# First choices of the experts written into the output, second choices added to it

## The diff under test

The token's own part is no longer computed and stored in the token pass. Its scale and shift as a function of the scaled row are put beside the weights in two more columns of the row that is scattered (rows of 261 words instead of 259). For a tile of first choices ScalarE rebuilds the own part from the loaded row into `s_u`, VectorE adds the weighted expert output to it, and GpSimd writes the rows to the output with an indirect DMA that does not accumulate. Second choices are added as before. Every row has exactly one first choice, so every row of the output is written. The waits for the token pass's stores are gone; the scatter of a batch waits for the two new columns.

```diff
--- before.py
+++ after.py
@@ -53,7 +53,7 @@
 PAD_DST = 8191
 EPS = 1e-5
 NE = 8
-XW = C + 3
+XW = C + 5
 BATCH = (8, 8, 8, 7, 6, 5, 4, 3)
 NBT = len(BATCH)
 BFIRST = tuple(sum(BATCH[:b]) for b in range(NBT))
@@ -103,7 +103,7 @@
                 "f2_o_mm f2_x2 f2_st f2_ag f2_var f2_rstd f2_xn f2_t f2_xnt f2_z_mm f2_z f2_keep",
                 "kv_k_mm kv_v_mm kv_sqk kv_sqv kv_v kv_ss kv_v1 kv_pv kv_root kv_inv kv_n1 kv_n2 kv_n3 kv_krs kv_kn "
                 "kv_dots_mm kq_mm kq_add",
-                "c_st c_ag c_x34 c_x4 c_x4_t c_x4t c_r_mm c_r c_var c_rstd c_small"):
+                "c_st c_ag c_x4 c_x4_t c_x4t c_r_mm c_r c_var c_rstd c_small"):
             for n_, step_ in enumerate(steps.split()):
                 take_turns(f"tile_step_{n_}", step_, NT)
         for s in range(2):
@@ -149,8 +149,6 @@
                 ("early_c", "kmax_mm", 0, "r_rank_mm"), ("early_d", "negmax", 0, "r_tiles"), ("early_e", "zerob", 1, "r_count_mm")):
             take_turns(lane, first, count_)
             take_turns(lane, then_, 0)
-        for j, lane in enumerate(("load_0", "load_1", "store_c_0", "store_c_1")):
-            take_turns(lane, f"s_out{j}", 0)
         for step_ in ("g0", "g1"):
             for h in range(RS):
                 take_turns(f"rows{h}", f"{step_}_rows{h}", 16 * GRP * len(range(h, G, RS)))
@@ -476,7 +474,7 @@
         c_veps = ar.take(NT)
         c_rstd = ar.take(NT)
         c_shift = ar.take(NT)
-        c_both = ar.take(NT)
+        c_inv = ar.take(NT)
         posf = ar.take(BMAX * 2).rearrange("p (t k) -> p t k", k=2)
         pos = ar.take(NT * 2, I32).rearrange("p (t k) -> p t k", k=2)
         after_c = ar.at
@@ -511,7 +509,7 @@
         b2_b = ar.take(8 * C).rearrange("p (e n) -> p e n", e=8)
         zero_t = ar.take(XW)
         s_x = [ar.take(XW) for _ in range(SPB)]
-        c_x34 = [ar.take(C) for _ in range(8)]
+        s_u = [ar.take(C) for _ in range(4)]
         ar = Arena(s_at)
         s_t = [ar.take(C) for _ in range(4)]
         s_y = [ar.take(C) for _ in range(4)]
@@ -841,9 +839,7 @@
                     first = (k * RH + NE * CAPT + j) * P
                     sp.dma_start(xs_d[first:first + P, :], zero_t).then_inc(sem(f"x4_zero{k}"), 16)
             for t in range(NT):
-                sp.wait_ge(*upto("c_x34", t + 1))
-                r = rows_of(t)
-                sp.dma_start(out[t * P:t * P + r, :], c_x34[t % 8][0:r, :]).then_inc(sem(f"s_out{t % 8}"), 16)
+                sp.wait_ge(*upto("c_x4", t + 1))
                 if t % 5 == 2 and t // 5 < NE:
                     sp.dma_start(w1_sb[:, t // 5, :, :], w1[t // 5, :, :].rearrange("(k p) n -> p k n", p=P)).then_inc(sem("w_moe_in"), 16)
                 if t % 5 == 4 and t // 5 < NE:
@@ -963,7 +959,9 @@
             def give(t):
 
                 if t in BFIRST:
-                    pool.wait_ge(*upto("r_pos", BFIRST.index(t) + 1))
+                    b_ = BFIRST.index(t)
+                    pool.wait_ge(*upto("c_back", 2 * (QUAD_OF[BFIRST[b_] + BATCH[b_] - 1] + 1)))
+                    pool.wait_ge(*upto("r_pos", b_ + 1))
                 scatter(t, 0)
 
             given, waiting = 0, []
@@ -982,6 +980,12 @@
             for t in range(given, NT):
                 give(t)
 
+            def write_out(h):
+
+                pool.indirect_dma_start(
+                    out=out[:, :], out_offset=bass.IndirectOffsetOnAxis(ap=s_x[h].bitcast(I32)[:, C:C + 1], axis=0),
+                    in_=s_y[h % 4], in_offset=None, bounds_check=N - 1, oob_is_err=False).then_inc(sem(f"s_yout{h % 4}"), 16)
+
             def add_out(h):
 
                 pool.indirect_dma_start(
@@ -991,11 +995,9 @@
 
             for t in range(SPB):
                 scatter(t, 1)
-            for j in range(8):
-                pool.wait_ge(*upto(f"s_out{j}", 16 * len(range(j, NT, 8))))
             for q in range(NSH):
                 pool.wait_ge(*upto("s_y", q + 1))
-                add_out(q % SPB)
+                write_out(q % SPB)
                 if q + SPB < NT:
                     scatter(q + SPB, 1)
             for j in range(4):
@@ -1219,11 +1221,7 @@
                 return
             for _, (ta, tb, tc), u in first_tiles():
                 if ta is not None:
-                    act.wait_ge(*upto("c_small", 2 * (QUAD_OF[ta] + 1)))
-                    if due(ta - 7):
-                        act.wait_ge(*upto(f"s_out{ta % 8}", 16 * (ta // 8)))
-                    act.activation(c_x34[ta % 8], acc[:, ta, :], ACT.Identity, scale=c_both[:, ta:ta + 1], bias=c_shift[:, ta:ta + 1]).then_inc(sem("c_x34"), 1)
-                    act.wait_ge(*upto("c_x34", ta + 1))
+                    act.wait_ge(*upto("c_small", QUAD_OF[ta] + 1))
                     act.activation(acc[:, ta, :], acc[:, ta, :], ACT.Identity, scale=c_rstd[:, ta:ta + 1], bias=c_shift[:, ta:ta + 1]).then_inc(sem("c_x4"), 1)
                 if tb is not None:
                     act.wait_ge(*upto("c_x4_t", tb + 1))
@@ -1256,6 +1254,11 @@
                     act.activation(s_w1[h % 4], own, ACT.Copy).then_inc(sem("s_w1"), 1)
                     if due(q):
                         activate(q - 1, (h + SPB - 1) % SPB, ex[h])
+                    if k == 0:
+                        act.wait_ge(*upto(f"s_in{h}", 16 * (i + 1)))
+                        if due(q - 3):
+                            act.wait_ge(*upto("s_y", q - 3))
+                        act.activation(s_u[h % 4], s_x[h][:, 0:C], ACT.Identity, scale=s_x[h][:, C + 3:C + 4], bias=s_x[h][:, C + 4:C + 5]).then_inc(sem("s_u"), 1)
             activate(NST - 1, SPB - 1, windows(act, NST + 1, 1, tile_exp, NE - 1)[0])
             phase_end(act)
 
@@ -1944,7 +1947,10 @@
                         sl = slice(QFIRST[q], QFIRST[q] + QUAD[q])
                         dve.wait_ge(*upto("c_rstd", q + 1))
                         dve.scalar_tensor_tensor(c_shift[:, sl], c_mv[:, sl, 0], -1.0, c_rstd[:, sl], ALU.mult, ALU.mult).then_inc(sem("c_small"), 1)
-                        dve.tensor_tensor(c_both[:, sl], c_rstd[:, sl], rdeg[:, sl], ALU.add).then_inc(sem("c_small"), 1)
+                        dve.tensor_tensor(acc_rows[:, sl, C + 4], c_mv[:, sl, 0], rdeg[:, sl], ALU.mult).then_inc(sem("c_back"), 1)
+                        chain(dve.reciprocal(c_inv[:, sl], c_rstd[:, sl]))
+                        chain(dve.tensor_tensor(c_inv[:, sl], c_inv[:, sl], rdeg[:, sl], ALU.mult))
+                        dve.tensor_scalar(acc_rows[:, sl, C + 3], c_inv[:, sl], 1.0, None, ALU.add).then_inc(sem("c_back"), 1)
                 if t is not None:
                     q = QUAD_OF[t]
                     dve.bn_stats(c_stats[t % 2], acc[:, t, :]).then_inc(sem("c_st"), 1)
@@ -1975,7 +1981,11 @@
                 dve.wait_ge(*upto("s_t", q + 1))
                 if due(q - 3):
                     dve.wait_ge(*upto(f"s_yout{h % 4}", 16 * ((q - h % 4) // 4)))
-                dve.tensor_scalar(s_y[h % 4], s_t[h % 4], s_x[h][:, C + 1 + k:C + 2 + k], None, ALU.mult).then_inc(sem("s_y"), 1)
+                if k == 0:
+                    dve.wait_ge(*upto("s_u", q + 1))
+                    dve.scalar_tensor_tensor(s_y[h % 4], s_t[h % 4], s_x[h][:, C + 1:C + 2], s_u[h % 4], ALU.mult, ALU.add).then_inc(sem("s_y"), 1)
+                else:
+                    dve.tensor_scalar(s_y[h % 4], s_t[h % 4], s_x[h][:, C + 2:C + 3], None, ALU.mult).then_inc(sem("s_y"), 1)
 
             dve.wait_ge(*upto("w_moe_in", 16 * (2 + 2 * NE)))
             dve.wait_ge(*upto("r_tiles", 3))
```

## The computation

```python
# x: (6250, 256), after layer 1's graph and mixer parts
tokens = _layernorm(x)
probs = softmax(tokens @ router_w.T)
rw, re = top_k(probs, 2)
rw = rw / rw.sum(-1)
out = tokens
for e in range(8):
    h = gelu(tokens @ w1[e] + b1[e], approximate=False)
    y = h @ w2[e] + b2[e]
    out = out + combine[:, e:e + 1] * y      # combine holds rw at re, 0 elsewhere
return x + out
```

## Baseline

| | |
|---|---|
| median of 3 runs | 5434.48 us (5433.63 to 5435.35) |
| profiled execution, its own time | 5435.07 us |
| its span | 5433.3 us |
| PE busy | 3995.7 us (74%) |
| POOL busy | 3376.6 us (62%) |
| DVE busy | 2561.7 us (47%) |
| ACT busy | 1642.8 us (30%) |
| accumulating stores to the output (L987), x112 | 175.4 us busy on POOL, 1566 ns mean |

### One profiled run, no edit

One profiled execution on the slowest core, in us unless ns is written; L12 is line 12 of the kernel. 1 busy time (PEld: TensorE's weight loads), 2 busy tenths in 40 slices (PEclk: granted clock), 3 DMA queues, 4 the chain that ended last, 5 costly groups with the idle time before them and its releaser, 6 DMA issues.

```text
span 5433.3 us, 94896 instructions
## 1 busy us (share of the span) xinstructions
PE 3995.7 (74%) x18384; PEld 2852.2 (52%) x18385; DVE 2561.7 (47%) x8043; ACT 1642.8 (30%) x3940; POOL 3376.6 (62%) x3577
## 2 busy tenths in 40 slices
PE   4999677777767777775989667677766666666678
PEld 2444456555655555554557445455544444444557
DVE  6888556666655566664874322222211111111535
ACT  0222122222200000000223444445444444444534
POOL 0000677777777777776101577777777777776577
PEclk8999888899899898887999898999888888887599
DMA  2333454555555555554214433333333333334566
GB/s 80 144 137 144 135 138 140 141 142 140 144 152 158 154 161 159 160 154 128 76 65 152 128 112 112 112 111 113 112 112 112 113 113 113 112 109 119 155 120 106
DMA packets 399085, 691.23 MB, mean 127 GB/s; under 512 B 96624, under 2 KB 275616, under 8 KB 392020
## 3 DMA queue, kind: packets, MB, share of 16 engines
q0 software_dynamic: 171360, 435.98, 29.2%
q10 hardware_dynamic: 135244, 125.67, 7.9%
q1 hardware_dynamic: 92392, 128.55, 7.6%
HBM read 559.36 MB, written 130.78 MB: 127 GB/s over the span
## 4 chain that ended last, share of the span: by engine, by line
POOL 47%; issue 25%; PE 19%; DMA 5%; DVE 2%; ACT 1%; SPq 1%; POOLq 1%; ACTq 0%; DVEq 0%
POOL arena L713 46%; PE bank L2093 7%; DMA arena<-y_table,arena 2%; PE bank L2260 2%; PE bank L2310 2%; PE bank L2251 2%; PE bank L2004 1%; PE bank L2449 1%; DMA out_x<-arena 1%; PE bank L2417 1%; PE bank L2458 1%; PE bank L2322 1%; POOL out_x L987 1%; PE bank L2072 0%; PE bank L2241 0%
## 5 line engine op out<-in xcount | busy, mean ns | idle before, releaser
L2110 PE MATMUL bank<-arena 128*128 x7040 | 2073.7, 448 | 1098.5 <-SPq L533 888.8
L2110 PEld LDWEIGHTS bank<-arena 128*128 128x128 f32 x7040 | 1496.7, 221 | 1554.5 <-issue 1328.9
L713 POOL DMA_INDIRECT arena<-y_table,arena x1564 | 1496.7, 957 | 495.5 <-issue 463.8
L713 POOL DMA_INDIRECT arena<-z_table,arena x1564 | 1483.7, 949 | 493.0 <-issue 472.0
L1485 DVE TENSOR_TENSOR acc<-acc,bank 128x256 f32 x880 | 367.0, 417 | 1229.1 <-PE bank L2110 1211.0
L1180 ACT ACTIVATE arena<-iota,dl_t 128x128 f32<-128x128 f32 x1768 | 558.6, 387 | 272.6 <-PE bank L2378 267.1
L1529 DVE TENSOR_SCALAR arena<-iota,dl_t,arena 128x128 f32<-128x128 f32 x1764 | 498.4, 358 | 61.2 <-DVE arena L1524 33.3
L1184 ACT ACTIVATE arena<-arena,ones 128x512 f32<-128x512 f32 x442 | 318.9, 721 | 313.8 <-PE bank L2110 275.9
L2093 PE MATMUL bank<-arena 128*128 128x512 f32 x784 | 383.7, 612 | 40.5 <-ACT arena L1033 40.5
L917 POOL TENSOR_TENSOR arena<-arena,mhalf 128x1 f32<-128x1 f32 x49 | 27.3, 557 | 497.6 <-DVE arena L1415 497.6
L1500 DVE TENSOR_SCALAR arena<-arena,node_at 128x512 bf16<-128x512 uint16 x443 | 167.4, 378 | 325.2 <-DMA arena<-dst_rows 312.8
(11 more groups left out here) (397 smaller groups left out, 4981.3 us busy)
## 6 DMA issues: line engine op xcount, KB each, us to landing
arena<-dst_rows ACTq DMA_DIRECT2D x444, 128.0 KB
y_table<-arena SPq DMA_DIRECT2D x49, 1024.0 KB, 4.3
arena<-xn_t ACTq DMA_DIRECT2D x196, 128.0 KB
arena<-y_table,arena POOLq DMA_INDIRECT x1564
arena<-z_table,arena POOLq DMA_INDIRECT x1564
arena<-xn_by_expert SPq DMA_DIRECT2D x112, 129.5 KB, 2.5
xn_t<-arena ACTq DMA_DIRECT2D x98, 128.0 KB, 3.3
slice_weights_t<-arena ACTq DMA_DIRECT2D x49, 256.0 KB, 2.0
```

Source lines behind the costliest of these rows:

```text
L713: pool.indirect_dma_start(out=ring[:, at_:at_ + C], out_offset=None, in_=table, in_offset=bass.IndirectOffsetOnAxis(ap=idx_s[:, k:k + 1], ...
L2110: last = mm(bank[h % 2][:, 0:C], lhs[:, j, :], rows_, start=j == 0, stop=j == GRP - 1)
```

## Expected

GpSimd's issue of indirect DMAs was taken to pace the first 56 expert tiles. 5434.5 - 25 (cheaper stores) + 1.5 (ScalarE in the last 15 tiles) = 5411 us, range 5402 to 5437.

## Measured

The edit hardly moved the run time (-0.49%).

The changed kernel takes 5406.6 us (median of 5 runs, 5403.34 to 5410.29) where the kernel before takes 5433.79 us (5 runs): 27.2 us less, a ratio of 0.9951 with a 95% interval of 0.9936 to 0.9965.

What follows compares the result with a forecast made beforehand.

Steps and rivals of the forecast that it cites:

- GpSimd paces the first choices' tiles at 3.16 us, and would at 2.56 us after the change: First 56 expert tiles: accumulating store 1.58 us, scatter 0.98 us, 0.30 us before each; 2.56 us still exceeds TensorE's pace.
- The accumulation and not the bounds check makes the store dearer: First-pass stores: accumulation costs the extra 0.60 us, better than even odds; if the bounds check does, time stays near 5434 us.
- 41 x 0.60 = 25 us: First pass, the 41 tiles with a scatter beside them: each plain store saves GpSimd 0.60 us, 25 us gained.
- 1 to 2 us lost in the last 15 tiles: First pass's last 15 tiles, without scatters: ScalarE's added 0.59 us activation nears TensorE's pace, costing 1 to 2 us.
- The token pass gives little: Token pass: TensorE and ScalarE loop at about 2.02 us a step; ScalarE's dropped 0.59 us and the 49 stores lie in waiting.
- The reload of ScalarE's table: First pass: activation and Gelu share no table, two 1.28 us loads a tile, 4.4 us a tile, 5522 us; slower 0.07.

## Review

### Why the prediction was right, and where it missed

The forecast was 5411 us in a range of 5402 to 5437; 5406.6 us was measured. The main cause of the 27.2 us gained is GpSimd's time to issue the first choices' stores. An indirect store of 128 rows took it 1.57 us with accumulation and takes 1.00 us without, and for the 41 tiles beside which it also issues a scatter of 0.98 us GpSimd has no other slack than 0.30 us ahead of each instruction. From the first to the 41st store the time fell from 126.9 to 104.1 us, and the one further step with a scatter from 3.75 to 3.17 us, together 23.4 us.

- *GpSimd paces the first choices' tiles at 3.16 us, and would at 2.56 us after the change.* Right: the period is now 2.58 us. With one small operation of 0.57 us put on GpSimd ahead of each of these stores and the DMAs left as they were, the stretch grew by 19.4 us; the 0.50 us a tile by which GpSimd's round had grown make 20 us. The Trainium skill says ("DMA: Bandwidth & Descriptors", section "Issuing engines are not separate DMA queues") that the time on the sequencer to start a DMA is usually small relative to the DMA itself. Here it is shorter but not small, 1.6 us of issue and, in 29 accumulating stores of the kernel before, a median of 4.1 us from issue to landing (the row below); and as the stores come every 3.16 us, their transfers overlap while the issues stand one behind the other, so the issues set the pace:

```profile
out_x<-arena POOLq DMA_INDIRECT x29, 4.1
```

- *The accumulation and not the bounds check makes the store dearer*, held at somewhat better than even odds. Right, and shown within the changed kernel: with the same bounds check the plain store takes 999 ns and the accumulating one 1556 ns, while the scatter, which checks nothing, takes 994 ns. With the accumulation alone put back into the changed kernel the time was 5421.8 us, on a chip where the kernel before took 5427.35 us and the changed kernel would take 5401 us, an estimate from its ratio; with it alone taken out of the kernel before, 5400.7 us.
- *41 x 0.60 = 25 us.* The mechanism was right and the size slightly high: the store went to 1.00 us and not to 0.98, and the 41 steps with a scatter gave 23.4 us. Five single issues of 1.11 to 1.20 us in the changed kernel, in place of 1.0, took 0.9 us of the gain; the kernel before with plain stores alone has none such, and why they were longer was not tried.
- *1 to 2 us lost in the last 15 tiles, where ScalarE's added activation brings it close to TensorE's pace.* This step failed. The 14 steps without a scatter took 29.1 us before and 29.4 us after, and over the six kernels measured they took 29.0 to 29.7 us with the activation and 29.1 to 29.4 us without it: no loss shows beyond that spread. At the end of the pass 1.3 us were gained that the sum did not have: GpSimd waits there for all stores to land, and the last store of the pass and the first of the next lie 3.20 us apart instead of 4.49 (3.2 to 3.7 us in three kernels with plain stores, 4.1 to 4.5 us in three with accumulating ones). So 1.0 us was gained where 1.5 us had been taken off.
- *The token pass gives little, as ScalarE's dropped activation lies in time that it would wait anyway.* This holds for the regular steps, 2.02 us before and after. It missed the steps in which ScalarE was late already, as it had two tiles to scale back to back (two steps), a table to load (one) or had waited for VectorE (two): there the second activation of a tile made TensorE wait longer. These five steps became 0.43 to 0.61 us shorter, 2.5 us together, and 0.9 us more were gained ahead of the pass's first product for the router. The zero rows are issued 3.1 us earlier for it. The first load then starts 5.6 us instead of 7.1 us behind their issue, and 0.7 us is lost again in the issue itself and between the first load and the first store, so that 4.0 us remain in all. With the own part alone left out of the kernel before, this stretch goes from 141.9 to 138.1 us. Why the zero rows are waited for less long was not tried: the 49 stores that are gone had been issued by then, and in three other kernels without them the wait was 6.4 to 6.5 us.
- *The reload of ScalarE's table* as the strongest way to slower did not come. In the expert tiles ScalarE loads a table once, 1.28 us, ahead of the first Gelu, and none in either pass after that, with the new activation of 0.60 us standing between two of Gelu (another load of 1.28 us stands in the token pass of both kernels). With the new activation ScalarE is busy 1.7 us a tile, below GpSimd's 2.58:

```profile
L1243 ACT ACT_TABLE_LOAD x1 | 1.3, 1283 | 2.4 <-PE bank L2459 2.4
```

That the sum came within 5 us of the time is in part luck. The terms that were missed are 4.0 us in the token pass and 2.5 us behind the last scatter on the side of faster, and on the other side 1.6 us in the tiles with a scatter and 1.1 us in the second choices' stretch, which the change does not touch and which varies by as much from kernel to kernel. Together they take the predicted gain of 23.5 us to the 27.3 us by which the four stretches became shorter.

### What to carry to other kernels

Where an engine issues indirect DMAs one after another, add up its issue times for one round and compare them with the other engines' rounds; if they are the longest, the kind of DMA is a price of its own, and a first contribution that can be written instead of added is worth that price for every tile on the paced stretch, and little elsewhere (here 1.3 us, where GpSimd waits for the last stores to land). To judge an engine's slack, look at the rounds that are not regular, too: a wait seen in the usual round may be gone where two rounds' work comes together.

### What the runs showed of the hardware

- Accumulation in an indirect store of 128 rows of 1 KB from SBUF to DRAM cost GpSimd 0.56 us (1556 against 999 ns); the bounds check cost nothing that shows (999 ns with it, 994 ns for a scatter of rows 20 bytes longer without it; no run leaves out the check alone).
- The DMA engines work longer on it as well. From the first to the 41st store they were busy for 0.59 x 126.9 = 75 us with accumulating stores and for 0.49 x 104.1 = 51 us with plain ones, at the same number of stores, loads and scatters: about 0.6 us of all engines for each store. With the accumulation put back into the changed kernel it was 75 us again, and with it taken out of the kernel before 50 us. The queue of GpSimd's DMAs also moves twice as many packets: in 90 us of the first choices' tiles (packets, MB, share) 5499 for 29 stores and 29 scatters before and 3312 for 35 and 35 after, or 190 and 95 a tile, with about 0.25 MB a tile in both:

```profile
q0 software_dynamic: 5499, 7.18, 42.7%
...
q0 software_dynamic: 3312, 8.78, 26.5%
```

- The Trainium skill ("DMA: Bandwidth & Descriptors", section "SWDGE vs HWDGE vs iDMA") has accumulation during a DMA issued by GpSimd only. In this trace all stores of the expert tiles, of both kinds, are on GpSimd, so that the choice made here is between a dear store and a cheap one on the same engine.
- Accumulation is not all that lengthens an issue: the scatters of the last tile's 106 rows, which do not accumulate, took 1.56 to 1.58 us in both kernels, against 0.96 to 0.98 us for most of those of 128 rows. Why was not tried.
- A small GpSimd operation ahead of an indirect DMA is partly hidden: of 0.57 us it cost 0.50, as the gap ahead of the DMA shrank from 0.30 to 0.19 us.
